# A transformer block on eight cores: a deeper pipeline in the first stage, and the FFN's first outputs between the parts of the last layernorm

## The edit

In the first stage `front` is split into `stats` and `norm`. In the loop statistics are issued four tiles ahead, normalisation three, transposes two (before: two, two and one). x has four buffers in place of two; two of them, and two weight staging buffers, lie in places that are used only at the start. The first casts of the K/V weights are interleaved with the first tiles. The two blocks of wq are loaded later: the first after tile 3 is normalised, the second after tile 8's K/V product; before, the first went out at once and the second when the first had landed. The rope table rows are loaded from GpSimd's queue in place of SyncE's. In the third stage `wo_ln` becomes a generator with three parts. The last one, for tile 7, is issued in parts between the first four `up` calls. The scaling of `down_scale` on VectorE, which needs two loads, moves from before the second four `up` calls to after panel 2, and the second weight panel's loads are issued later in program order.

```diff
-        wstg = [at(f"wstg{i}", Z + kb, 2048, F32) for i, kb in enumerate((56, 64, 72, 184))]
+        wstg = [at(f"wstg{i}", Z + kb, 2048, F32) for i, kb in enumerate((184, 68, 160, 168))]
...
-        xb = [at(f"xb{i}", Z + 16 + 8 * i, 2048, F32) for i in range(2)]
+        xb = [at(f"xb{i}", Z + kb, 2048, F32) for i, kb in enumerate((16, 24, 184, 68))]
...
-            p.wait("sync", xb_free[t % 2])
-            t_x[t] = p.dma("sync", xb[t % 2][:], x[t * 128:(t + 1) * 128, :], "x%d" % (t % 2))
+            p.wait("sync", xb_free[t % 4])
+            t_x[t] = p.dma("sync", xb[t % 4][:], x[t * 128:(t + 1) * 128, :], "x%d" % (t % 4))
...
-        def front(t):
+        t_ag = [None] * NT
+        t_ng = [None] * NT
+
+        def stats(t):
+
             if t >= NT:
                 return
             b = t % 2
             p.wait("vector", t_x[t], bst_free[b])
             t_st = [p.v(lambda e, k=k: e.bn_stats(bst[b][:, k * 6:k * 6 + 6],
-                                                  xb[b][:, k * 512:(k + 1) * 512])) for k in range(4)]
-            ln_scalars(b, t_st)
+                                                  xb[t % 4][:, k * 512:(k + 1) * 512])) for k in range(4)]
+            p.wait("vector", *t_st)
+            t_ag[t] = p.v(lambda e: e.bn_aggr(mv[b][:, 0:2], bst[b][:]))
+            p.wait("vector", t_ag[t])
+            t_ng[t] = p.v(lambda e: e.tensor_scalar(mv[b][:, 5:6], mv[b][:, 0:1], -1.0, None, ALU.mult))
+
+        def norm(t):
+
+            if t >= NT:
+                return
+            b = t % 2
+            ln_rstd(b, t_ag[t], t_ng[t])
             p.wait("scalar", t_x[t], xn_free[b])
-            t_xn[t] = p.s(lambda e: e.activation(xn[b][:], xb[b][:], AF.Identity,
+            t_xn[t] = p.s(lambda e: e.activation(xn[b][:], xb[t % 4][:], AF.Identity,
                                                  bias=mv[b][:, 4:5], scale=mv[b][:, 3:4]))
             bst_free[b] = t_xn[t]
-            xb_free[b] = t_xn[t]
+            xb_free[t % 4] = t_xn[t]
...
-            p.wait("sync", cs_free[t % 4])
-            t_csr[t] = p.dma("sync", cs_rg[t % 4][:], csn[t * 128:(t + 1) * 128, :], "cs%d" % (t % 4))
+            p.wait("gpsimd", cs_free[t % 4])
+            t_csr[t] = p.dma("gpsimd", cs_rg[t % 4][:], csn[t * 128:(t + 1) * 128, :], "cs%d" % (t % 4))
...
-        for t in range(8, 12):
-            load_cs(t)
-        t_wq0 = []
-        for b in range(2):
+        t_wq0 = [None, None]
+
+        def load_wq0(b, after):
+            p.wait("gpsimd", after)
             for k in range(4):
-                tok = p.dma("gpsimd", wq0[b][:, k * 2048:(k + 1) * 2048],
-                            wq[b * 128:(b + 1) * 128, k * 2048:(k + 1) * 2048], "wql")
-            t_wq0.append(tok)
-            if b == 0:
-                p.wait("gpsimd", tok)
-        front(0)
+                t_wq0[b] = p.dma("gpsimd", wq0[b][:, k * 2048:(k + 1) * 2048],
+                                 wq[b * 128:(b + 1) * 128, k * 2048:(k + 1) * 2048], "wql")
+
+        t_w0 = [None] * 4
+        stats(0)
+        norm(0)
+        turn(0)
+        t_w0[0] = xb_free[2] = cast_w(0, l_w[0], "vector")
         load_x(2)
-        turn(0)
-        t_w0 = [cast_w(k, l_w[k], ("vector", "scalar")[k % 2]) for k in range(4)]
-        front(1)
+        t_w0[1] = xb_free[3] = cast_w(1, l_w[1], "scalar")
         load_x(3)
-        qi = 0
+        load_x(4)
+        stats(1)
+        norm(1)
+        turn(1)
+        t_w0[2] = cast_w(2, l_w[2], "vector")
+        t_w0[3] = cast_w(3, l_w[3], "scalar")
+        load_x(5)
+        stats(2)
+        norm(2)
+        load_x(6)
+        stats(3)
+        qi = q_flipped = 0
         for t in range(NT):
-            front(t + 2)
-            load_x(t + 4)
-            if t == 0:
-                kv_mm(0)
-                turn(1)
-            else:
-                turn(t + 1)
-                kv_mm(t)
-            spill(t + 1)
+            kv_mm(t)
+            norm(t + 3)
+            load_x(t + 7)
+            turn(t + 2)
+            spill(t + 2)
+            if t == 1:
+                load_wq0(0, t_xn[3])
+                for c in range(8, 12):
+                    load_cs(c)
             if t >= 1:
                 k_flip(t - 1)
-            if qi >= 1:
+            if qi > q_flipped:
                 q0_flip(qi - 1)
+                q_flipped = qi
             kv_out(t)
+            stats(t + 4)
             load_cs(t + 4 if t >= 8 else 0)
+            if t == 8:
+                load_wq0(1, t_kv[8])
             if t >= 8 and qi < 16 and t % 3 != 2:
                 q0_mm(qi)
                 q0_rope(qi)
...
             t_y = p.s(lambda e: e.activation(yb[b][:], woP[b][:], AF.Identity,
                                              bias=mv[b][:, 4:5], scale=mv[b][:, 3:4]))
+            yield
             p.wait("vector", t_y, t_xr[t])
             t_x2[t] = p.v(lambda e: e.tensor_add(xres[b][:], yb[b][:], xres[b][:]))
...
             t_sp[t] = p.dma("sync", xr2sp[t * 128:(t + 1) * 128, :], xres[b][:], "sp%d" % b)
+            yield
             p.wait("vector", t_x2[t], t_y)
...
-        wo_ln(7)
+        ln7 = wo_ln(7)
+        next(ln7)
         o_done = t_w[7][3]
...
-        p.wait("sync", o_done, t_sp[6], t_sp[7], t_xn2[6], t_xn2[7])
-        p.wait("scalar", t_x2[6], t_x2[7])
-        load_panel(1)
-        t_outs = p.dma("sync", outs_sb[:], bass.AP(outsc, 0, [[0, 128], [1, 1]]), "c1")
...
         for hcl in range(4):
             up(0, hcl, 0)
+            next(ln7, None)
+        p.wait("sync", o_done, t_sp[6], t_sp[7], t_xn2[6], t_xn2[7])
+        p.wait("scalar", t_x2[6], t_x2[7])
+        load_panel(1)
         wo_turn(7)
+        t_outs = p.dma("sync", outs_sb[:], bass.AP(outsc, 0, [[0, 128], [1, 1]]), "c1")
         p.wait("sync", t_x2T[7])
         t_dns = p.dma("sync", sf_sb[:], bass.AP(dns, 0, [[0, 128], [1, 2048]]), "cso")
-        p.wait("vector", t_dns, t_outs)
-        t_sf = p.v(lambda e: e.tensor_scalar(sf_sb[:], sf_sb[:], outs_sb[:], None, ALU.mult))
...
+                if n == 2:
+                    p.wait("vector", t_dns, t_outs)
+                    t_sf = p.v(lambda e: e.tensor_scalar(sf_sb[:], sf_sb[:], outs_sb[:], None, ALU.mult))
```

More of the change, by code:

```diff
@@ L116, in build_nc @@
         p = Prog(nc, block, stack)
-        for s in ("t", "v", "s", "x0", "x1", "cs0", "cs1", "cs2", "cs3", "cso", "c0", "c1", "g", "idl", "wql",
+        for s in ("t", "v", "s", "x0", "x1", "x2", "x3", "cs0", "cs1", "cs2", "cs3", "cso", "c0", "c1", "g", "idl", "wql",
                   "wa0", "wa1", "wa2", "wa3", "wb0", "wb1", "wb2", "wb3", "wf0", "wf1", "wf2", "wf3",
                   "wp1", "wp2", "wp3", "sg0", "sg1", "sg2", "sg3",
-                  "xr0", "xr1", "xr2", "xr3", "sp0", "sp1", "sp2", "so", "xs0", "xs1", "xs2", "rl0", "rl1"):
+                  "xr0", "xr1", "xr2", "xr3", "sp0", "sp1", "sp2", "so", "xs0", "xs1", "xs2", "rl0", "rl1",
+                  "cf0", "cf1"):
             p.sem(s)
@@ L198, in build_nc @@
         t_x = [None] * NT
-        xb_free = [None, None]
+        xb_free = [None] * 4
         def load_x(t):
@@ L605, in reload_cs @@
                 p.wait("sync", cf_free[t % 2])
-                t_cf[t] = p.dma("sync", cs_f[t % 2][:], csn[t * 128:(t + 1) * 128, :], "cs%d" % (t % 2))
+                t_cf[t] = p.dma("sync", cs_f[t % 2][:], csn[t * 128:(t + 1) * 128, :], "cf%d" % (t % 2))
             def reload(t):
@@ L938, in wo_ln, with run @@
             p.wait("sync", t_xn2[t])
+        def run(g):
+            for _ in g:
+                pass
         def wo_turn(t):
@@ L967, in build_nc @@
         wo_mm(4)
-        wo_ln(4)
+        run(wo_ln(4))
         sign_w(0, 0, 0)
@@ L975, in build_nc @@
         load_res(6)
-        wo_ln(5)
+        run(wo_ln(5))
         sign_w(0, 2, 0)
@@ L981, in build_nc @@
         load_res(7)
-        wo_ln(6)
+        run(wo_ln(6))
         wo_mm(7)
         wo_turn(6)
-        wo_ln(7)
+        ln7 = wo_ln(7)
+        next(ln7)
         o_done = t_w[7][3]
```

## What the kernel has to compute

```python
def block(x, wq, wk, wv, wo, up_w, down_w, up_scale, down_scale, output_scale):   # x: (2, 4096, 2048) f32
    h = layernorm(x)                                  # (x - mean) / sqrt(var + 1e-5)
    q, k, v = h @ wq, h @ wk, h @ wv                  # 32 query heads, 8 kv heads, head size 64
    q, k = rope(q), rope(k)
    a = softmax(q @ k.T / 8) @ v                      # each kv head serves 4 query heads
    x = x + layernorm(a @ wo)
    h = layernorm(x)
    u = relu((h @ sign(up_w).T) * up_scale)           # 8192 hidden
    f = ((u @ sign(down_w).T) * down_scale) * output_scale
    return x + layernorm(f)
```

## Baseline

| | |
|---|---|
| time, median of 3 runs | 2464.87 us (2456.34 to 2599.87) |
| profiled execution | 2455.18 us, span 2453.6 us on the slowest core |
| TensorE busy | 2239.6 us (91%) |
| ScalarE busy | 1504.2 us (61%) |
| VectorE busy | 863.7 us (35%) |
| GpSimd busy | 45.4 us (2%) |
| DMA | 273.15 MB, 111 GB/s on average |

### Profiler output for the unedited kernel

One profiled execution on the slowest core, in us unless ns is written; L12 is line 12 of the kernel. 1 busy time (PEld: TensorE's weight loads), 2 busy tenths in 40 slices (PEclk: granted clock), 3 DMA queues, 4 the chain that ended last, 5 costly groups with the idle time before them and its releaser, 6 DMA issues.

```text
span 2453.6 us, 39589 instructions; the slowest of 8 cores (2435.3 to 2453.6 us)
## 1 busy us (share of the span) xinstructions
PE 2239.6 (91%) x15260; PEld 1180.5 (48%) x15260; DVE 863.7 (35%) x1536; ACT 1504.2 (61%) x1443; POOL 45.4 (2%) x75
## 2 busy tenths in 40 slices
PE   2688889999999999988999989799999999999996
PEld 1344445555555555544555554344444444444443
DVE  2566733333333333322244444221121122112158
ACT  2644459999999999999999983322322232222324
POOL 1000010000000000000000100000000000000000
PEclk9799999999999999999999999899999999999998
DMA  8455541011110100120454644633443334433463
GB/s 219 144 182 179 170 93 26 13 39 48 39 48 29 36 1 1 23 48 1 74 108 91 119 120 162 240 137 137 163 176 142 137 143 174 163 138 137 167 236 146
DMA packets 56519, 273.15 MB, mean 111 GB/s; under 512 B 14736, under 2 KB 14736, under 8 KB 32656
## 3 DMA queue, kind: packets, MB, share of 16 engines
q1 hardware_dynamic: 45216, 234.51, 26.5%
q0 software_dynamic: 9936, 35.69, 8.6%
q10 hardware_dynamic: 1184, 0.43, 0.1%
HBM read 276.92 MB, written 29.36 MB: 125 GB/s over the span
## 4 chain that ended last, share of the span: by engine, by line
PE 74%; DVE 8%; ACT 7%; issue 6%; DMA 5%; DVEq 0%; SPq 0%; ACTq 0%; POOL 0%
PE woP L62 35%; PE pv L512 14%; PE sc L62 9%; PE fP L62 8%; ACT ex L496 5%; PE kvP L62 3%; PE qP L62 2%; DMA wstg<-wkv 1%; PE tpP L66 1%; DVE rpF L310 1%; DMA W<-wkv 1%; DMA xresF<-x 1%; DVE rpF L313 1%; DMA wo<-wo 1%; DVE bst L253 1%
## 5 line engine op out<-in xcount | busy, mean ns | idle before, releaser
L496 ACT ACTIVATE ex<-sc,ebias 128x1024 bf16<-128x1024 f32 x1024 | 1061.0, 1188 | 74.4 <-PE sc L62 65.6
L871 ACT ACTIVATE pan<-stg 128x2048 bf16<-128x2048 f32 x128 | 234.3, 1898 | 612.7 <-PE woP L62 603.2
L512 PE MATMUL pv<-ex,VT 128*128 128x256 bf16 x4096 | 539.0, 275 | 5.6 <-DVE nsA L525 4.9
L512 PEld LDWEIGHTS pv<-ex,VT 128*128 128x128 bf16 x4096 | 360.3, 98 | 151.9 <-issue 115.7
L62 PE MATMUL sc<-QT,KT 64*128 64x256 bf16 x4096 | 336.9, 274 | 43.2 <-ACT ex L496 41.8
L62 PEld LDWEIGHTS sc<-QT,KT 64*128 64x128 bf16 x4096 | 151.6, 94 | 250.5 <-issue 234.3
L62 PE MATMUL woP<-xn2Tb,pan 128*128 128x512 bf16 x1024 | 233.1, 381 | 7.0 <-DVE hidb L1017 5.7
L62 PE MATMUL woP<-xn2Ta,pan 128*128 128x512 bf16 x1024 | 233.2, 381 | 6.6 <-DVE hida L1017 5.5
L62 PE MATMUL woP<-pan,hidb 128*128 128x512 bf16 x1024 | 223.5, 379 | 0.0
L62 PE MATMUL woP<-pan,hida 128*128 128x512 bf16 x1024 | 223.5, 379 | 0.0
L525 DVE COPY nsA<-pv 128x512 f32<-128x512 f32 x64 | 44.1, 690 | 388.3 <-PE pv L512 388.3
(11 more groups left out here) (104 smaller groups left out, 1558.6 us busy)
## 6 DMA issues: line engine op xcount, KB each, us to landing
stg<-upw SPq DMA_DIRECT2D x64, 1024.0 KB, 7.2
stg<-dnw SPq DMA_DIRECT2D x64, 1024.0 KB, 7.4
xb<-x SPq DMA_DIRECT2D x32, 1024.0 KB, 5.9
wo<-wo POOLq DMA_DIRECT2D x48, 512.0 KB, 7.7
xsp<-xnT_rg SPq DMA_DIRECT2D x24, 512.0 KB, 5.4
xnT_rl<-xsp SPq DMA_DIRECT2D x24, 512.0 KB, 3.4
out<-dacc SPq DMA_DIRECT2D x16, 512.0 KB, 2.9
wstg<-wkv SPq DMA_DIRECT2D x4, 1024.0 KB, 26.3
```

The source lines that it names most:

```text
L496: t_e[s] = p.s(lambda e: e.activation(ex[s % NE][:], sc[s % 3][:], AF.Exp, bias=ebias[:], scale=0.125))
L512: t_pv[s] = p.do("tensor", lambda e, o=o, r=r, c=c, first=first, last=last: e.matmul(pv[:, r * 256:(r + 1) * 256], VT[:, o:o + 128], ex[s ...
L871: t_sign[n, k] = p.s(lambda e: e.activation(pan[n % 2][:, k * 2048:(k + 1) * 2048], stg[sl][:], AF.Sign))
```

## Timing with the edit

The edit saved 4.5% of the run time.

The changed kernel is faster by more than the forecast: the ratio to the kernel before is 0.9553 (95% interval 0.9489 to 0.9616). That is about 2354 us; the forecast was 2400 us with a range of 2374 to 2428. Three of its first four runs were disturbed, with one die slower than the other, so the median of the four, 2457.57 us, says nothing of the change; the profiled execution took 2353.59 us, its span is 2352.0 us (before: 2455.18 and 2453.6 us).

What follows compares the result with a forecast made beforehand. First stage and FFN seam overlap no longer stage, so savings reach the end; own tiles bound by the DVE, ACT, TensorE loop, attention by ACT. 15 + 15 + 25 + 10 = 65 us, from 2464.87 to 2400 us, range 2374 to 2428.

Steps and rivals of the forecast that it cites:

- the pair of terms for the 32 tiles of the first stage: First stage after the start: 15 us less up to tile 8's K/V product, 25 us less from there to last Q product.
- The start: Weight load and next x tile at kernel start: with wq held back until tile 3 is normalised, 15 us less.
- Own tiles: First stage, from the loads to tile 8's K/V product: a tile falls from about 8 to 6 us, 15 us less.
- Later tiles: Tile 8 to last Q product: transposing two tiles ahead removes about two thirds of 37.9 us copy waits, 25 us less.
- The FFN's start: Seam from output projection to FFN: 10.60 us down_scale broadcast wait moves two panels later, outputs between layernorm parts; 10 us less.
- Attention between: Attention between first stage and FFN seam: set by ACT, stays unchanged.
- The way to the other side: First stage: normalisation before copies in ACT's queue, colliding DMA; 24 later tiles 1.5 us longer each, about 2490 us; slower 0.03.

Runs made afterwards that it cites:

- old seam: Changed kernel with the FFN's start as before: last layernorm whole ahead of first outputs, second panel's loads and down_scale scaling in old places; 2363.04 us, single execution.

## Looking back

### Why the prediction was wrong

The direction was right, the size was not: 65 us were forecast, the spans differ by 101.6 us. (The forecast time also started 9.7 us high, from the median of 2464.87 us where the profiled execution took 2455.18.) The step that failed is the pair of terms for the 32 tiles of the first stage, 15 + 25 us: they counted part of TensorE's waits as removed and put the change in its working time at nothing. Over these tiles TensorE's idle time fell by 48.8 us and its working time by 27.1 us.

**The main cause.** The change takes the transposes out of the place in front of the K/V product and runs them two tiles ahead, with normalisation three and statistics four tiles ahead. Before, TensorE's queue held transposes of the next tile, then the product of this one, and the product's result fed rope, statistics, normalisation and ScalarE's copies out of the transposes' buffers, for which the transposes after the next waited: the product stood inside the loop that set the pace. On the chain of the kernel before a turn of two own tiles takes 16.3 us, 5.16 of them the product; in the changed kernel it takes 10.7 us, and the product is not on it. With the whole order of before put back into the changed kernel, and its new loads kept, the first attention score comes at 315.3 in place of 247.5 us and the kernel takes 0.9818 of the time before (0.976 to 0.9876) in place of 0.9553. That is 68 of the 90 us by which the first stage became shorter. With only the normalisation put back to two tiles ahead, 13.6 of the 68 us are lost. The other 54 belong to the place of the transposes and to the earlier statistics; no run took these two apart, and that it is the product's place is read from the chain.

**What the forecast left out: the clock behind the waits.** It counted the waits that go away and priced the work at its fast durations. But behind the waits of 4 to 5 us TensorE ran on the lower level, 1.2 in place of 2.4 GHz (granted clock 0.50 from 82.6 to 87.0 us): 16 transposes took 1.93 in place of 1.06 us, the 16 matmuls of the product up to 5.77 in place of 3.62, and both stood in the loop. Between tile 1's product and the first score TensorE was busy 225.6 us before, at granted clocks of 0.82 and 0.93, and 198.6 us after, at 1.00. Of these 27 us, 24.4 are products and transposes of equal number at the higher clock, and 2.6 are repeated transposes of Q that the changed loop leaves out; the sum had neither. With the old order put back, and the same number of matmuls as in the changed kernel, 24.5 us of working time came back. In the kernel before, with the gaps filled by matmuls that nobody reads, the granted clock went to 1.00 from 80 us on and the first score came 16 us earlier, although nothing else had changed. The Trainium skill, page "TensorE: Matmul & The Clock Gate", section "HAM oscillation — how this bites in real kernels", describes a loop whose every turn waits and starts again at the lower clock. This trace agrees (waits of 4.62 us and more at every second own tile, transposes at 1.93 us behind them), with the difference that here ScalarE's copies and not a DMA ended the wait.

Term by term:

- The start, forecast 15 us because wq's loads would no longer run beside the first weights: measured 14.2 us up to tile 1's product. With wq loaded at the start again the first score came 14.6 us later. The term and its reason were right.
- Own tiles, forecast 15 us from 8 to 6 us a tile: measured 26.5 us between tile 1's and tile 8's products, 9.1 to 5.3 us a tile; 17.9 us of it is idle time and 8.6 working time. The 124.44 us that the forecast read as tile 8's product were tile 9's (tile 8's starts at 117.66 us), and the pace before was taken too fast. The pair of tiles fell from 16.3 to 10.7 us.
- Later tiles, forecast 25 us as "about two thirds" of the waits for copies behind tile 8 (37.9 us): measured 49.4 us from tile 8's product to the first score, 30.9 us of idle time and 18.5 of working time. This is the term that was furthest off. Of all the 55 us of waits for copies in the stage 49 went, and the clock came on top. From about 120 to 220 us the changed kernel's TensorE is busy without a pause.
- The FFN's start, forecast 10 us: measured 14.1 us from the first product of the third stage to the end of the FFN's long run; with the old seam alone this stretch was 932.5 us long, against 933.1 before and 919.0 in the changed kernel. The forecast priced only the 10.60 us wait for the broadcast of down_scale, behind which TensorE stood idle for 5.72 us; another 5.47 us were a wait among the first outputs, whose release stood behind the whole layernorm in VectorE's queue, and 2 us came from the long run itself.
- Attention between, forecast as unchanged: 2.9 us longer, and between 1125 and 1135 us in all eight profiled executions; nothing of the change shows there.

The way to the other side was that normalisation, in front of the copies in ScalarE's queue and behind the statistics and ropes, would close a longer loop. Over the own tiles the changed kernel's chain is this loop (statistics, normalisation, copies, transposes, rope), but its turn of 10.7 us for two tiles is shorter than the old one of 16.3. Normalising a tile later, with the transposes where the change puts them, cost 13.6 us of the first score (ratio to the kernel before 0.9641, 0.9622 to 0.9661). DMA did fill up (share 0.95 to 1.02 from 40 to 140 us), but four buffers bridge it: with two the first score came 27.8 us later (ratio 0.9696, 0.9677 to 0.9715). These shares overlap and do not add up to the 90 us; the new loads and buffers (and Q transposed once) under the old order gave 22 us. Of the order's 68 us TensorE's idle time makes 43.4 and its working time 24.5; that is an account of time and not of causes, since slow work inside the loop also lengthens the waits. What the clock is worth by itself was tried only in the kernel before, where filling the gaps gave the 16 us.

### What to carry to other kernels

Look for the loop that closes across engine queues, and move work that the loop does not need, here a product, out of the stretch between a wait and what it feeds; running a short producer two steps ahead did it. Where TensorE waits several us at every turn, price not only the wait but the work behind it at the lower clock, and read the granted clock of that stretch before summing. Deeper order and buffers belong together: each without the other kept only part of the gain (of 90 us in the first stage, 62 with two buffers and 22 with the old order).

### What the runs showed of the hardware

Giving TensorE more work shortened the kernel: 18 unread matmuls in each of four gaps and 10 in each later one raised the granted clock of the first stage from between 0.76 and 0.96 to 1.00 (windows of 20 and 40 us from 80 to 300 us), and the ratio to the kernel before was 0.9927 (0.9897 to 0.9957). And with four x buffers a tile of x took 11.5 us from issue to landing in the median, against 5.9 us before, with DMA moving 226 to 316 GB/s from 40 to 140 us, and yet the stage became shorter: from 39.6 us on VectorE's statistics never waited for x in the changed kernel, while with two buffers they waited 31.8 us in 13 places.
